# Mark sums and list words moved from VectorE to GpSimd, two buffers for the list words, and blocks without GpSimd drains

### Which function is being tuned?

```python
# h: (16, 192, 512). 64 rows of each sequence come from a state-space kernel, 128 from a softmax table.
h = h + attn(layernorm(h))                       # projection, conv, scan, gate, output projection
x = layernorm(h).reshape(-1, 512)                # 3072 tokens
router_probs = softmax(x @ gate_weight.T)        # 32 experts
router_top_value, router_indices = top_k(router_probs, 8)
routing_weights = router_top_value / sum(router_top_value)
# the last 4 of the 8 experts are replaced by the most similar of the first 4 where similarity >= 0.5
combine = sum(one_hot(rerouted_indices, 32) * routing_weights[..., None], axis=1)
for e in range(32):                              # every expert, weighted by its column of combine
    g, u = split(x @ gate_up[e].T)
    y = y + (silu(g) * u) @ down[e].T * combine[:, e:e+1]
h = h + y
```

### What was edited?

POOL adds the marks into `macc` and does two of the adds of the list words. DVE reads the places from PSUM without a copy. The columns and marks of every pair follow directly behind its weights. The words `slot` and `toki` have two buffers, with a semaphore each. Pair 6's places stand between the output products of step 7. The cuts of the late lists change in that step (0, 5, 9, 20, 24 in place of 0, 3, 6, 10, 24). The blocks end without a GpSimd drain. The softmax scaling is three `tensor_scalar` in place of one `tensor_tensor`.

```diff
-        with nc.Block() as block:
+        with nc.Block(no_gpsimd_drain=True) as block:
...
                 def list_places(k):
                     pool.wait_ge(slot_done, k + 1)
-                    if k:
-                        pool.wait_ge(scat, k * (3 * TOPK * 16))
-                    nc.gpsimd.tensor_tensor(slotf[:], posk[:], on[:], ALU.add).then_inc(listed, 1)
+                    if k >= 2:
+                        pool.wait_ge(scat[k % 2], k // 2 * (3 * TOPK * 16))
+                    own.step(nc.gpsimd.tensor_tensor(slotf[:], posk[:], hif[:], ALU.add))
+                    own.step(nc.gpsimd.tensor_tensor(slotf[:], slotf[:], base[:], ALU.add))
+                    nc.gpsimd.tensor_tensor(slotf[:], slotf[:], on[:], ALU.add).then_inc(listed, 1)
                     pool.wait_ge(listed, k + 1)
-                    own.step(nc.gpsimd.tensor_copy(slot[:], slotf[:]))
+                    own.step(nc.gpsimd.tensor_copy(slot[k % 2][:], slotf[:]))
+
+                def count_marks(k):
+                    pool.wait_ge(ring_pe, made("pl", k, 0))
+                    for j in range(2):
+                        own.step(nc.gpsimd.tensor_tensor(macc[:], macc[:], mk[:, j], ALU.add))
+                    nc.gpsimd.tensor_tensor(macc[:], macc[:], mk[:, 2], ALU.add).then_inc(macc_done, 1)
...
+                    cuts = (0, 3, 6, 10, 3 * TOPK) if pairs(n) else (0, 5, 9, 20, 3 * TOPK)
                     if listed_late(w):
                         list_places(w)
+                        count_marks(w)
...
                     if listed_early(r):
                         list_places(r)
-                        fill_lists(0, 24)
+                        count_marks(r)
+                        fill_lists(r, 0, 3 * TOPK)
...
                         output(i, 1)
+                    if listed_early(r) and pairs(i):
+                        places(r)
...
                     if k:
                         dve.wait_ge(w_out, k * 96)
+                        dve.wait_ge(macc_done, k)
...
-                def router_counts(k):
+                def router_places(k):
                     dve.wait_ge(ring_pe, made("pl", k, 0))
-                    v.tensor_copy(pos[:], bank("pl", k, 0)[:, 0:3 * E].rearrange("p (j e) -> p j e", j=3)).then_inc(pos_done, 1)
-                    dve.wait_ge(pos_done, k + 1)
-                    for j in range(2):
-                        own.step(v.tensor_tensor(macc[:], macc[:], mk[:, j], ALU.add))
-                    v.tensor_tensor(macc[:], macc[:], mk[:, 2], ALU.add).then_inc(macc_done, 1)
+                    pos = bank("pl", k, 0)[:, 0:3 * E].rearrange("p (j e) -> p j e", j=3)
...
-                    own.step(v.scalar_tensor_tensor(posk[:], hif[:], -float(P * SLOT_COLS - 1), posk[:], ALU.mult, ALU.add))
-                    own.step(v.scalar_tensor_tensor(posk[:], topf[:], float(EXP_TILES), posk[:], ALU.mult, ALU.add))
-                    if k:
-                        dve.wait_ge(scat, k * (3 * TOPK * 16))
-                    own.mark(v.tensor_copy(toki[:], tokf[:]))
+                    own.mark(v.tensor_scalar(hif[:], hif[:], -float(P * SLOT_COLS - 1), None, ALU.mult))
+                    own.mark(v.tensor_scalar(base[:], topf[:], float(EXP_TILES), None, ALU.mult))
+                    if k >= 2:
+                        dve.wait_ge(scat[k % 2], k // 2 * (3 * TOPK * 16))
+                    own.mark(v.tensor_copy(toki[k % 2][:], tokf[:]))
...
                     if pairs(i):
                         skip(i, 4)
                         skip(i, 5)
-                    if listed_late(w):
-                        router_columns(w)
...
                         router_weights(r)
+                        router_columns(r)
                     if pairs(i):
                         square_columns(i)
...
                             residual(i, j)
+                        if listed_early(r) and j == 1:
+                            router_places(r)
...
-                    if listed_early(r):
-                        router_columns(r)
...
-                    if listed_early(r):
-                        router_counts(r)
-                        router_places(r)
```

More of the change, by code:

```diff
@@ L723, in ring_order @@
             order += [(c, n, k) for c, k in XZ_ORDER]
-        if 0 <= i < PAIRS:
-            order += [("o", i, j) for j in range(N_BLK)]
+        for j in range(N_BLK):
+            if 0 <= i < PAIRS:
+                order.append(("o", i, j))
+            if j == 1 and i == PAIRS - 1:
+                order.append(("pl", i - 1, 0))
         if n < PAIRS:
@@ L729, in ring_order @@
             order += [("bc", n + 1, 0), ("bc", n + 1, 1)]
-        if i - 1 >= PAIRS - 2:
+        if i == PAIRS:
             order.append(("pl", i - 1, 0))
@@ L788, in build_layer @@
         mk = s.sb("mk", [P, 3, E], BF16)
-        pos = s.sb("pos", [P, 3, E])
+        base = s.sb("base", [P, 3, TOPK])
         posk = s.sb("posk", [P, 3, TOPK])
@@ L793, in build_layer @@
         slotf = s.sb("slotf", [P, 3, TOPK])
-        slot = s.sb("slot", [P, 3, TOPK], I32)
-        toki = s.sb("toki", [P, 3], I32)
+        slot = [s.sb(f"slot{n}", [P, 3, TOPK], I32) for n in range(2)]
+        toki = [s.sb(f"toki{n}", [P, 3], I32) for n in range(2)]
         gf = s.sb("gf", [P, 2])
@@ L877, in build_layer @@
         w_out = s.sem("w_out")
-        scat = s.sem("scat")
+        scat = [s.sem(f"scat{n}") for n in range(2)]
         counted = s.sem("counted")
@@ L1006, in list_places, with fill_lists @@
                     pool.wait_ge(slot_done, k + 1)
-                    if k:
-                        pool.wait_ge(scat, k * (3 * TOPK * 16))
-                    nc.gpsimd.tensor_tensor(slotf[:], posk[:], on[:], ALU.add).then_inc(listed, 1)
-                    pool.wait_ge(listed, k + 1)
-                    own.step(nc.gpsimd.tensor_copy(slot[:], slotf[:]))
-                def fill_lists(first, last):
+                    if k >= 2:
[3 more added lines that the diff above has]
+                    nc.gpsimd.tensor_tensor(slotf[:], slotf[:], on[:], ALU.add).then_inc(listed, 1)
+                    pool.wait_ge(listed, k + 1)
+                    own.step(nc.gpsimd.tensor_copy(slot[k % 2][:], slotf[:]))
[4 more added lines that the diff above has]
+                    nc.gpsimd.tensor_tensor(macc[:], macc[:], mk[:, 2], ALU.add).then_inc(macc_done, 1)
+                def fill_lists(i, first, last):
                     for q in range(first, last):
@@ L1016, in fill_lists @@
                         pool.indirect_dma_start(
-                            out=a["slots"], out_offset=bass.IndirectOffsetOnAxis(ap=slot[:, j, k:k + 1], axis=0),
-                            in_=toki[:, j:j + 1], in_offset=None,
-                            bounds_check=P * SLOT_COLS - 1, oob_is_err=False).then_inc(scat, 16)
+                            out=a["slots"], out_offset=bass.IndirectOffsetOnAxis(ap=slot[i % 2][:, j, k:k + 1], axis=0),
+                            in_=toki[i % 2][:, j:j + 1], in_offset=None,
+                            bounds_check=P * SLOT_COLS - 1, oob_is_err=False).then_inc(scat[i % 2], 16)
                 project_text(0)
@@ L1034, in _ @@
                     if listed_late(w):
-                        fill_lists(0, 3)
+                        fill_lists(w, cuts[0], cuts[1])
                     if pairs(i):
@@ L1040, in _ @@
                     if listed_late(w):
-                        fill_lists(3, 6)
+                        fill_lists(w, cuts[1], cuts[2])
                     if pairs(i):
@@ L1045, in _ @@
                     if listed_late(w):
-                        fill_lists(6, 10)
+                        fill_lists(w, cuts[2], cuts[3])
                     if pairs(i):
@@ L1050, in _ @@
                     if listed_late(w):
-                        fill_lists(10, 24)
+                        fill_lists(w, cuts[3], cuts[4])
                     if listed_early(r):
                         list_places(r)
-                        fill_lists(0, 24)
-                pool.wait_ge(scat, PAIRS * 3 * TOPK * 16)
+                        count_marks(r)
+                        fill_lists(r, 0, 3 * TOPK)
+                for n in range(2):
+                    pool.wait_ge(scat[n], PAIRS // 2 * 3 * TOPK * 16)
             @block.scalar
@@ L1188, in take_bank @@
                         elif was == "pl":
-                            pe.wait_ge(pos_done, j + 1)
+                            pe.wait_ge(pos_done, j * 3 + 3)
                         else:
@@ L1366, in _ @@
                         project_bc(n + 1)
-                    if listed_early(r):
+                    if listed_early(r) and not pairs(i):
                         places(r)
@@ L1480, in router_choices @@
                     own.step(v.reciprocal(sm[:], sm[:]))
-                    own.step(v.tensor_tensor(lg[:], lg[:], sm[:].unsqueeze(2).to_broadcast([P, 3, E]), ALU.mult))
+                    for j in range(3):
```

(30 more changed lines are left out.)

### What did one profiled run look like?

One profiled execution on the slowest core, in us unless ns is written; L12 is line 12 of the kernel. 1 busy time (PEld: TensorE's weight loads), 2 busy tenths in 40 slices (PEclk: granted clock), 3 DMA queues, 4 the chain that ended last, 5 costly groups with the idle time before them and its releaser, 6 DMA issues. The chain is left out here.

```text
span 1779.1 us, 31373 instructions
## 1 busy us (share of the span) xinstructions
PE 1574.6 (89%) x9263; PEld 1146.1 (64%) x9264; DVE 971.2 (55%) x2325; ACT 730.3 (41%) x1592; POOL 781.5 (44%) x638
## 2 busy tenths in 40 slices
PE   7999999997599999999999670099999999999996
PEld 7999999975477576675766340066655666666564
DVE  5555554523768998889789545034333343433443
ACT  2525253522776765857658100033333333333332
POOL 4230300011042357677675567545544555555554
PEclk9999999988799998998899575599999999999999
DMA  7210000003355352443423110167767777777665
GB/s 267 77 60 1 13 1 13 1 18 134 114 152 143 93 153 77 134 130 93 151 64 90 27 37 2 60 181 190 159 154 188 162 181 167 169 183 182 162 114 92
DMA packets 97703, 195.20 MB, mean 110 GB/s; under 512 B 38391, under 2 KB 46879, under 8 KB 92880
## 3 DMA queue, kind: packets, MB, share of 16 engines
q0 software_dynamic: 36992, 88.26, 23.1%
q1 hardware_dynamic: 60624, 105.78, 19.5%
HBM read 144.15 MB, written 49.84 MB: 109 GB/s over the span
## 5 line engine op out<-in xcount | busy, mean ns | idle before, releaser
L1888 PE MATMUL moe_ps_gu<-moe_wgu,moe_xt 128*128 x960 | 331.9, 489 | 0.0
L1746 POOL DMA_INDIRECT out_h<-moe_yy,moe_idx_s x121 | 190.9, 1578 | 256.2 <-DVE moe_idx_s L1808 117.4
L1016 POOL DMA_INDIRECT scratch_slots<-lay_toki,lay_slot x192 | 219.9, 1145 | 59.0 <-issue 58.1
L1888 PEld LDWEIGHTS moe_ps_gu<-moe_wgu,moe_xt 128*128 128x128 f32 x960 | 173.7, 191 | 96.6 <-issue 1.2
L1785 ACT ACTIVATE moe_sl<-moe_ps_gu 128x192 f32<-128x192 f32 x120 | 39.7, 331 | 365.7 <-PE moe_ps_gu L1888 336.2
L1411 DVE SCALAR_TENSOR_TENSOR lay_xa<-lay_ring,head_cw,lay_xa 128x378 f32<-128x378 f32 (+5 forms) x240 | 141.9, 609 | 54.4 <-ACT lay_xa L1068 46.0
L1197 PE MATMUL lay_ring<-lay_xnt,win_sb 128*128 128x128 f32 (+2 forms) x1152 | 167.6, 292 | 4.3 <-DVE lay_xa L1411 2.0
L1281 PE MATMUL lay_ring<-head_wout,lay_yb 128*128 128x512 f32 x384 | 170.1, 597 | 0.0
L1197 PEld LDWEIGHTS lay_ring<-lay_xnt,win_sb 128*128 128x128 f32 (+2 forms) x1152 | 150.6, 200 | 10.5 <-issue 3.8
L1740 POOL DMA_INDIRECT moe_xg<-scratch_xg,moe_idx_g x123 | 131.4, 1069 | 47.5 <-issue 28.7
L247 POOL TENSOR_TENSOR tok_vv<-tok_w 128x512 f32<-128x512 f32 x16 | 16.6, 1040 | 259.7 <-ACT tok_w L449 225.5
(11 more groups left out here) (290 smaller groups left out, 2961.5 us busy)
## 6 DMA issues: line engine op xcount, KB each, us to landing
lay_m<-scratch_cum SPq DMA_DIRECT2D x16, 1536.0 KB
moe_wgu<-in_wgu SPq DMA_DIRECT2D x32, 768.0 KB
moe_wd<-in_wd SPq DMA_DIRECT2D x32, 384.0 KB
out_h<-lay_hres SPq DMA_DIRECT2D x48, 128.0 KB
scratch_xg<-lay_x SPq DMA_DIRECT2D x48, 128.0 KB
win_sb<-in_win SPq DMA_DIRECT2D x1, 4384.0 KB, 16.3
tok_u_raw<-in_tok_u SPq DMA_DIRECT2D x16, 256.0 KB, 4.5
tok_v_raw<-in_tok_v SPq DMA_DIRECT2D x16, 256.0 KB, 5.1
```

The lines of the kernel that those rows point to most:

```text
L1016: pool.indirect_dma_start(out=a["slots"], out_offset=bass.IndirectOffsetOnAxis(ap=slot[:, j, k:k + 1], axis=0), in_=toki[:, j:j + 1], in_o ...
L1746: pool.indirect_dma_start(out=a["out"], out_offset=bass.IndirectOffsetOnAxis(ap=idx_s[n][:, 0:1], axis=0), in_=yy[n][:], in_offset=None, b ...
L1888: last = mm(ps_gu[b][:], xt[b][:, t], wgu[:, bass.ds(r * KD + t, 1)].rearrange("p o n -> p (o n)"), start=t == 0, stop=t == KD - 1)
```

### What were the times without the change?

| | us |
|---|---|
| timed runs, median of 3 (range) | 1768.21 (1763.48 to 1771.48) |
| profiled execution, its own time | 1780.81 |
| profiled execution, span | 1779.1 |
| first instruction of the layer block | 416.0 |
| first instruction of the experts block | 1146.0 |

### Did it help?

Change in run time: -1.1%.

The changed kernel takes 1749.01 us (median of 7 runs, 1745.99 to 1755.67) against 1768.21 us of the kernel before in 7 runs beside it. The ratio is 0.9886 with a 95% interval of 0.9865 to 0.9907, so 16 to 24 us are gone. The profiled execution took 1748.62 us, its span is 1746.9 us. The profiled execution of before took 1780.81 us, 12.6 us over its own median, so the two spans differ by more than the change is worth; the table behind the experiments shows where the excess lies.

What follows compares the result with a forecast made beforehand. The prediction took PE to bound steps 0 to 6 and POOL's scatter queue the end of the layer block; 1768 - 11 (that end) - 3 (drain) - 2 (steady steps) = 1752 us, range 1740 to 1763.

Steps and rivals of the forecast that it cites:

- The end of the block: End of the layer block, where POOL issues the list scatters: new cuts and second buffer, less new adds, save 11 us.
- ten scatters of pair 5 fewer: End of the layer block: new cuts leave 4 scatters instead of 14 behind POOL's idle time, filling it for 9.0 us.
- the waits of 1.55 and 1.56 us for landings gone: End of the layer block: the second buffer removes POOL's two waits for landings, 1.55 and 1.56 us.
- new adds: End of the layer block: POOL's added adds give back about 1 us of the saving.
- DVE would stay ahead of POOL: End of the layer block: DVE has the last pair's words at about 1087 us, before POOL asks near 1091.
- The drain: Between last scatter and the experts' first instruction, 9.45 us: dropping the drain saves an estimated 3 us.
- The steady steps: Layer block before its end: DVE loses mark sums and PSUM copy but takes columns ahead of residuals; 2 us saved in all.
- The strongest way to the other side: Layer block steps: POOL's seven small operations and the earlier columns cost PE 20 us, giving 1772 us; chance of slower 0.04.

### Why was the prediction right, and where it was not?

The prediction was 1752 us, range 1740 to 1763; the measured time is 1749.0 us. The main cause of the gain is the end of the layer block, where POOL issues one scatter of list words after another and is the bound. With two buffers of list words and the new cuts of the late lists alone, put into the kernel before, the time fell by 14.1 us (1752.1 us). The second cause is POOL's drain at the end of each block: taken out alone it gave 6.9 us (2.5 to 11.1), put back alone into the changed kernel it cost 9.5 us (3 to 16 by my estimate). The moves of work between DVE and POOL, alone, took 1768.4 us, the same as before.

- **The end of the block: 11 us were forecast.** The sum was ten scatters of pair 5 fewer behind the point where POOL had been idle for 9.60 us, the waits of 1.55 and 1.56 us for landings gone, and about 1 us of new adds. From the start of POOL's last gate product to the end of its last scatter the trace of before has 126.2 us, that of the changed kernel 113.6 us: 12.6 us. The mechanism was right and the size was nearly so. It was forecast too that DVE would stay ahead of POOL, and it did: it had the last pair's words at 1076.9 us, 5.1 us before POOL took them.
- **The drain: 3 us were forecast, the mis-sized term.** The gap of 9.45 us between the last scatter and the experts was seen, but only a third of it was given to the drain, without a row that showed it, and the drain at the end of the program was left out. Both stand in the trace of before as rows of their own: 7.90 us at the end of the layer block and 2.51 us at the end of the program, 10.4 us in all. With the drain gone the gap is 1.57 us, and the program's end is about 2.5 us shorter. The intervals of the times reach down to 3 us; the gap does not.
- **The steady steps: a gain of 2 us was forecast, and they lost about 4.** From POOL's second gate product of step 1 to that of step 7, six steps, it took 438.7 to 439.9 us in the three profiles with all the moves, and 434.7 to 435.3 us in three without them. This step failed, in two ways. It counted what DVE was spared, the sums of marks and a copy out of PSUM. But DVE's sum of marks, 0.17 us by itself, had lasted 6.90 us beside POOL's gate product, and with the sum gone the next cast of DVE lasted 5.35 us beside it; what was still saved went into a wait for ACT of 1.74 us. And it named where the rest was put, but gave that no sum: the columns and marks, 2.7 us of DVE, went to a place ahead of the square sums and of the residuals and x*dt, whose PSUM banks PE needs. PE then waited 8.6 us for residuals and 7.0 us for x*dt. With the columns of pairs 0 to 5 put back alone, the first wait was gone, the second was 3.6 us, and the six steps took 434.0 us.
- **The strongest way to the other side** named exactly this move of the columns, and seven small operations of POOL in each step ahead of the token norm, at 20 us together. The columns' part was real at a fifth of that price. Of the seven operations two had stood there before, so five are new, 40 in the whole program. They did not show in the steady steps: with them kept and the columns put back, the steps were as short as without any of the moves (434.0 against 434.7 to 435.3 us). They showed only at the end, where POOL is packed: 113.6 us with them, 112.1 without.

So the forecast lay as close as 3 us partly by luck: a drain sized 7 us too low and an end sized 2 us too low met steady steps sized 6 us too well. By the terms of the trace the sum is 12.6 + 10.4 - 4 = 19 us, and 19.2 were measured; the end of the block alone differs by 1 us between two profiles of the same code (126.2 and 127.3 us), so the agreement is closer than the terms are known. None of the moves is needed for the gain: the kernel before with buffers, cuts and no drains took 1741.7 us.

Not separated by a run: the buffers from the cuts, and POOL's operations from the other moves. That the moves cost time, and that the cost lies in the columns' place, rests on PE's waits and on the length of the steps in the profiles, one of each kernel; the times of the kernels with the columns put back and without any moves, 1744.8 and 1741.7 us, have intervals that overlap that of the changed kernel. Why DVE's small operations last as long as POOL's gate product was not tried.

### What carries over to other kernels?

Where a stretch ends on one engine's queue of equal operations, count those behind its last idle stretch, and look for some that can be issued in that idle time; a second buffer lets the next batch be made ready meanwhile. Before sizing what a block's end costs, read each engine's drain at the line that closes the block: it counts only where that engine drains last. When work is moved off a busy engine, ask first whether its long duration is work or a wait that the next operation will take over, and then what the rest was put in front of: here 2.7 us ahead of operations that free banks cost the steps more than they gained.

### What did the runs show of the hardware?

POOL's drain at the end of a block has a length of its own for each block, the same in all four profiles that have it: 7.897 us at the end of the layer block, with 112 to 126 us between the last gate product and the last scatter, 2.508 us at the program's end, 1.15 and 0.67 us at the ends of the first two blocks. The scatters had been waited for with a semaphore before it started, so it is not their landing. What sets the length was not tried. The Trainium skill, page "VectorE: DVE Perf Modes", section "The DRAIN you can't avoid", tells of drains of about 12 ns on all five engines, from what stands ahead of and behind the kernel. SP's 7 ns are near that; the others at the ends of blocks here are not (19 to 794 ns on DVE, 0.2 to 3.7 us on PE, 0.67 to 7.90 us on POOL), so the figure is no guide to them.

Small operations of DVE that met POOL's gate product, a sum of marks (128x32, 0.17 us by itself) or a cast (128x24, 0.18 us by itself), lasted until about 0.04 us behind its end: up to 7.4 us for the sum and 6.4 us for the cast. Every profile has four steps with such a wait or more.

A scatter of 128 words costs POOL 1.28 us from start to start at the end of the block (0.97 us busy, 0.30 us before the next) in every kernel here, so a pair's 24 take 30.7 us, and nothing that was moved around them changed that. In the steady steps single ones were busy for up to 4.7 us.

In the experts block, where neither the code nor its order was changed, the profiles took between 629.9 and 640.4 us, of which the last drain explains 2.5. That, and the steps' 447.9 against 435 us at a lower granted clock, is why two profiles alone did not settle a change of 19 us.
